# Two graph layers on one core: layer 1's attention turned partly by TensorE and partly by DMA

**Profile.** One profiled execution on the slowest core, in us unless ns is written; L12 is line 12 of the kernel. 1 busy time (PEld: TensorE's weight loads), 2 busy tenths in 40 slices (PEclk: granted clock), 3 DMA queues, 4 the chain that ended last, 5 costly groups with the idle time before them and its releaser, 6 DMA issues.

```text
span 855.3 us, 17732 instructions
## 1 busy us (share of the span) xinstructions
PE 827.0 (97%) x7139; PEld 714.2 (84%) x7139; DVE 788.1 (92%) x1009; ACT 760.6 (89%) x732; POOL 224.9 (26%) x446
## 2 busy tenths in 40 slices
PE   7489999999999999999999999999999999999997
PEld 7468888888998888889888888988888898888876
DVE  3999999999999999999999999999999999997865
ACT  2899999999999999999999999999999999998763
POOL 2033232323312233332223333222233321222100
PEclk9799999999999999999999999999999999999999
DMA  9999786666688766668866667886666678611000
GB/s 212 239 131 172 151 149 102 122 130 131 141 155 148 106 120 130 132 139 154 151 104 122 130 131 139 153 153 104 126 124 136 135 151 155 103 31 24 13 2 10
DMA packets 39969, 106.07 MB, mean 124 GB/s; under 512 B 11088, under 2 KB 23504, under 8 KB 32208
## 3 DMA queue, kind: packets, MB, share of 16 engines
q0 software_dynamic: 20864, 66.06, 53.5%
q1 hardware_dynamic: 18592, 38.80, 12.7%
q10 hardware_dynamic: 432, 0.07, 0.1%
HBM read 138.48 MB, written 2.10 MB: 164 GB/s over the span
## 4 chain that ended last, share of the span: by engine, by line
PE 83%; DVE 9%; ACT 4%; issue 2%; DMA 1%; POOLq 0%; POOL 0%; ACTq 0%; DVEq 0%
PE work L290 23%; PE sums L410 23%; PE sums L438 12%; PE work L381 6%; PE work L382 6%; PE work L386 6%; PE sums L439 6%; DVE att1T L996 2%; DVE att L908 2%; ACT att L677 1%; ACT att L634 1%; PE sums L444 1%; PE work L315 1%; ACT att L654 1%; ACT att0T L666 1%
## 5 line engine op out<-in xcount | busy, mean ns | idle before, releaser
L290 PE MATMUL work<-ident,att 128*128 128x128 f32 x2072 | 256.2, 275 | 14.0 <-DVE att L1098 12.6
L290 PEld LDWEIGHTS work<-ident,att 128*128 128x128 f32 x2072 | 233.6, 142 | 22.7 <-DVE att L1098 13.0
L410 PE MATMUL sums<-h_all,att0T 128*128 128x128 f32 x2048 | 244.2, 275 | 0.0
L410 PEld LDWEIGHTS sums<-h_all,att0T 128*128 128x128 f32 x2048 | 236.1, 192 | 0.1
L438 PE MATMUL sums<-k_parts,att1T 128*128 128x257 f16 x1024 | 182.3, 274 | 0.3 <-DVE att1T L996 0.2
L439 PE MATMUL sums<-k_parts,att1T 128*128 128x129 f16 x1024 | 177.3, 218 | 0.0
L996 DVE SCALAR_TENSOR_TENSOR att1T<-work,att1T 128x1024 f16<-128x1024 f32 x128 | 152.3, 1209 | 12.9 <-ACT att1T L687 12.8
L687 ACT ACTIVATE att1T<-work 128x1024 f16<-128x1024 f32 x127 | 129.4, 1029 | 27.9 <-PE work L290 27.9
L921 DVE SCALAR_TENSOR_TENSOR att<-att,cut 128x2048 f32<-128x2048 f32 x62 | 145.2, 2346 | 0.0
L672 ACT ACTIVATE att<-work 128x1024 f32<-128x1024 f32 x128 | 127.7, 1028 | 19.5 <-PE work L386 19.5
L960 DVE CUSTOM_DVE_ANT_0 att<-att,mask 128x2048 f32<-128x2048 f32 x62 | 141.3, 2282 | 2.0 <-ACT att L672 2.0
(11 more groups left out here) (123 smaller groups left out, 669.6 us busy)
## 6 DMA issues: line engine op xcount, KB each, us to landing
mask<-adj POOLq DMA_DIRECT2D x31, 1024.0 KB, 8.6
mask_zero<-zero_cols SPq DMA_DIRECT2D x29, 1024.0 KB, 5.0
mask_zero<-adj POOLq DMA_DIRECT2D x29, 1024.0 KB, 11.7
att<-x SPq DMA_DIRECT2D x4, 512.0 KB, 6.7
k_parts<-ks POOLq DMA_DIRECT2D x2, 1024.0 KB, 19.7
x_sb<-x SPq DMA_DIRECT2D x32, 64.0 KB, 2.8
out<-x SPq DMA_DIRECT2D x32, 64.0 KB, 4.8
mask<-adj POOLq DMA_DIRECT2D x2, 512.0 KB, 6.6
```

Of the source, the lines that this page charges most:

```text
L290: mm = pe.transpose(place[:, b * P:(b + 1) * P], source(c * PER + b), ident[:, :])
L410: mm = pe.matmul(acc0, att0T[:, k * P:(k + 1) * P], h_all[:, k, :], start=(k == 0), stop=(k == BLOCKS - 1))
```

**Old kernel.**

| | before |
|---|---|
| median of 3 runs | 854.62 us (854.02 to 854.94) |
| span of the profiled execution | 855.3 us |
| TensorE busy | 827.0 us, 97% |
| VectorE busy | 788.1 us, 92% |
| ScalarE busy | 760.6 us, 89% |
| GpSimd busy | 224.9 us, 26% |
| chain that ended last | TensorE 83%, VectorE 9%, ScalarE 4%, DMA 1% |
| DMA queues | software 66.06 MB, 53.5%; hardware 38.80 MB, 12.7% |
| VectorE, zero mask by tensor_scalar, 128x4096 bf16 | 1.22 us each |
| VectorE, zero mask by tensor_tensor (tiles 1, 2), 128x4096 bf16 | 2.28 us each |
| VectorE, cut 128x2048 and 128x1024 f32 in SBUF | 2.35 and 1.28 us each |
| VectorE, low part 128x1024 out of PSUM | 1.21 us each |
| VectorE, layer 1's two combining steps (`finish1`) | 0.35 us each |

**Task.**

```python
# N = 4096 nodes, D = 128; x [N, D] f32, adj [N, N] int32 (0 or 1)
def layer0(x, W, a, adj):                       # graph attention
    h = x @ W
    e = leaky_relu((h @ a_src)[:, None] + (h @ a_dst)[None, :], 0.2)
    valid = (adj > 0) & (h.sum(axis=1) != 0)[None, :]
    att = where(valid, softmax(where(valid, e, -1e9), axis=1), 0)
    L, top = valid.sum(axis=1), att.max(axis=1)
    attention = where(att >= 1e-4, att, 0) * L[:, None]
    attention = where((top > 1e-4)[:, None], attention, 0)
    return elu(h + attention @ h)

def layer1(q, ks, adj):                         # masked attention over keys ks [N, D]
    scores = leaky_relu(q @ ks.T, 0.2)
    return softmax(where(adj > 0, scores, -9e15), axis=1) @ ks

x = layernorm(x + layer0(x, W, a, adj))
out = layernorm(x + layer1(x, ks, adj))
```

**Change tried.**

- `turn1` now transposes only the first 12 of layer 1's 32 blocks, in two fills of 6. ScalarE copies them as float32 and TensorE multiplies them in float32 with `k_whole` (`sum_whole`).
- The other 20 blocks are split in SBUF before the transpose: ScalarE writes the float16 high part (`split_high`), VectorE the low part, in two pieces, over the place of the values just read (`low_part1`). SyncE issues three DMA transposes per tile, one for high and two for low, and TensorE multiplies a slot later, by three instructions per block (`sum_split`). Only the last tile has all its blocks turned by TensorE.
- The exponentials of both layers are one pass of 4096 columns, not two halves.
- The second load of the adjacency and the laying of zeros go; VectorE makes the zero mask by a `min` of two bfloat16 rows. There are 4 mask buffers, for 3.
- `finish1` has one combining step less, and x1 has three buffers.
- The PSUM slots are handed out by one list, and every engine's order is new, GpSimd's too.

```diff
-            def turn1(u, c, layer0):
-                pe.wait_ge(exp1, 2 * u + 1 + (c // 2 if u < TILES - 1 else c))
...
-                turn(work[:, (2, 0, 1, 2)[c], :], c, lambda b: att1[:, b * P:(b + 1) * P]).then_inc(turned1, 1)
-            def sum1(u, c):
...
-                    pe.matmul(acc, high1T[:, part], k_parts[:, k, 0:2 * D + 1], start=(k == 0), stop=False)
-                    mm = pe.matmul(acc[:, D:], low1T[:, part], k_parts[:, k, D:2 * D + 1], start=False, stop=(k == BLOCKS - 1))
+            def turn1(u, i):
+                blocks = fill_blocks(i)
+                pe.wait_ge(exp1, u + 1 if u < TILES - 1 else u + blocks[-1] // PER + 1)
+                wait_place("turn1", u, i)
+                into = place("turn1", u, i)
+                for n, b in enumerate(blocks):
+                    mm = pe.transpose(into[:, n * P:(n + 1) * P], att1[:, b * P:(b + 1) * P], ident[:, :])
+                mm.then_inc(turned1, 1)
+            def sum_whole(u, i):
+                pe.wait_ge(copied1, 2 * u + i + 1)
...
+                for k in fill_blocks(i):
+                    mm = pe.matmul(acc1, whole1T[:, k * P:(k + 1) * P], k_whole[:, k, :], start=(k == 0), stop=False)
+                mm.then_inc(summed1, 1)
+            def split_sum(blocks):
+                for b in blocks:
+                    k = b - WHOLE_BLOCKS
                     part = slice(k * P, (k + 1) * P)
+                    pe.matmul(acc1, high1T[:, part], k_parts[:, k, 0:D + 1], start=False, stop=False)
+                    pe.matmul(acc1[:, 0:D], high1T[:, part], k_parts[:, k, D + 2:], start=False, stop=False)
+                    mm = pe.matmul(acc1, low1T[:, part], k_parts[:, k, 0:D + 1], start=False, stop=(b == BLOCKS - 1))
                 mm.then_inc(summed1, 1)
+            def sum_split(u, i):
...
+                if i == 0:
+                    pe.wait_ge(high_turned, 16 * (u + 1))
+                pe.wait_ge(low_turned[i], 16 * (u + 1))
+                split_sum(range(WHOLE_BLOCKS + i * PIECE_BLOCKS, WHOLE_BLOCKS + (i + 1) * PIECE_BLOCKS))
```

SyncE's transposes, and its order in the steady slots:

```diff
+            def turn_high(u):
+                sp.wait_ge(high_ready, u + 1)
+                if u > 0:
+                    sp.wait_ge(summed1, 4 * u)
...
+                sp.dma_start_transpose(high1T.rearrange("p (b r) -> p b r", r=P), high1[:, :]).then_inc(high_turned, 16)
+            def turn_low(u, i):
+                sp.wait_ge(low1, 2 * u + (1 if i == 1 else 2))
+                if u > 0:
+                    sp.wait_ge(summed1, 4 * u)
...
+                sp.dma_start_transpose(low1T[:, piece(i)].rearrange("p (b r) -> p b r", r=P),
+                                       att1_halves[:, low_at(i)]).then_inc(low_turned[i], 16)
             def slot(t):
...
+                load_x(t)
+                turn_low(t - 1, 1)
+                turn_low(t - 1, 0)
+                turn_high(t - 1)
+                store(t - 3)
```

TensorE's order in the steady slots:

```diff
             def slot(t):
-                u, w = t - 1, t - 2
-                score(u, 3)
-                turn0(t, 0)
                 turn0(t, 1)
                 turn0(t, 2)
+                turn0(t, 3)
                 sum0(t, 0)
-                turn0(t, 3)
                 sum0(t, 1)
                 sum0(t, 2)
-                turn1(u, 0, True)
+                turn1(t - 1, 0)
                 sum0(t, 3)
-                turn1(u, 1, True)
-                if w >= 0:
-                    sum1(w, 2)
-                    sum1(w, 3)
-                turn1(u, 2, True)
-                turn1(u, 3, True)
-                sum1(u, 0)
+                sum_split(t - 2, 0)
+                sum_split(t - 2, 1)
+                turn1(t - 1, 1)
+                sum_whole(t - 1, 0)
                 turn_q(t)
-                sum1(u, 1)
-                for c in range(3):
-                    score(t, c)
+                sum_whole(t - 1, 1)
+                score(t, 0)
+                score(t, 1)
+                score(t, 2)
+                score(t, 3)
+                turn0(t + 1, 0)
```

ScalarE (the bend of layer 1 waits for the transposes that read the place it writes) and its order in the steady slots:

```diff
             def bend1(u, c):
                 act.wait_ge(scored, 4 * u + c + 1)
                 if u > 0:
-                    act.wait_ge(turned1, 4 * (u - 1) + c + 1)
...
+                    if (c + 1) * PER > WHOLE_BLOCKS:
+                        act.wait_ge(low1, 2 * u)
+                    for i in range(2):
+                        if low_at(i).start < 2 * (c + 1) * CHUNK and low_at(i).stop > 2 * c * CHUNK:
+                            act.wait_ge(low_turned[i], 16 * u)
...
+            def raise1(u):
                 act.wait_ge(bias1_ready, u + 1)
...
+                nc.scalar.activation(att1[:, :], att1[:, :], ACT.Exp, bias=bias1[u % 2][:, :]).then_inc(exp1, 1)
...
+            def split_high(u):
+                act.wait_ge(exp1, u + 1)
+                if u > 0:
+                    act.wait_ge(high_turned, 16 * u)
+                nc.scalar.activation(high1[:, :], att1[:, WHOLE_COLS:N], ACT.Copy, scale=LIFT).then_inc(high_ready, 1)
...
             def slot(t):
...
                 copy0(t, 1)
                 copy0(t, 2)
...
                 copy0(t, 3)
...
+                raise1(t - 1)
+                split_high(t - 1)
+                copy1(t - 1, 0)
                 elu_exp(t)
...
+                bend0(t + 2)
+                copy1(t - 1, 1)
                 q_high_part(t)
...
+                raise0(t + 2)
+                bend1(t, 0)
+                bend1(t, 1)
+                bend1(t, 2)
+                bend1(t, 3)
+                copy0(t + 1, 0)
```

VectorE:

```diff
             def zero_mask(f):
...
+                nc.vector.tensor_tensor(mask_zero[:, :], mask[f % MASKS][:, :], zero_cols[:, :],
+                                        ALU.min).then_inc(zero_masked, 1)
...
+            def low_part1(u, i):
+                dve.wait_ge(high_ready, u + 1)
+                if i == 0:
+                    dve.wait_ge(low1, 2 * u + 1)
+                nc.vector.scalar_tensor_tensor(att1_halves[:, low_at(i)], att1[:, piece_cols(i)], LIFT, high1[:, piece(i)],
                                                ALU.mult, ALU.subtract).then_inc(low1, 1)
...
             def slot(t):
...
+                offset1(t - 1)
+                zero_mask(t + 2)
+                threshold0(t + 1)
+                mask0(t + 2)
                 residual0(t)
...
+                low_part1(t - 1, 1)
                 elu(t)
...
+                finish1(t - 2)
                 normalise0(t)
...
+                low_part1(t - 1, 0)
                 q_low_part(t)
...
+                build_mask(t + 3)
+                cut(t + 1, 0)
+                cut(t + 1, 1)
+                mask1(t, 0)
+                mask1(t, 1)
+                normalise1(t - 3)
```

More of the change, by code:

```diff
@@ L43, in graph_layers @@
     QUARTER = N // QUARTERS
-    assert D == P and CHUNKS == 4 and TILES >= 4
+    WHOLE_BLOCKS = 2 * FILL_BLOCKS
+    SPLIT_BLOCKS = BLOCKS - WHOLE_BLOCKS
+    PIECE_BLOCKS = SPLIT_BLOCKS // 2
+    WHOLE_COLS = WHOLE_BLOCKS * P
+    SPLIT_COLS = SPLIT_BLOCKS * P
+    PIECE_COLS = PIECE_BLOCKS * P
+    LAST_SPLIT = [(b, min(b + PER, BLOCKS)) for b in range(WHOLE_BLOCKS, BLOCKS, PER)]
+    assert D == P and CHUNKS == 4 and TILES >= 4 and FILL_BLOCKS <= PER
     adj_rows = adj.rearrange("(t p) n -> t p n", p=P)
@@ L282, in _ @@
+            first_slots()
+            for t in range(5, TILES - 5):
                 slot(t)
+            last_slots()
             for p in range(2):
@@ L287, in _, with turn, wait_place @@
         def _(pe):
-            def turn(place, c, source):
+            def turn(into, c, source):
                 for b in range(PER):
-                    mm = pe.transpose(place[:, b * P:(b + 1) * P], source(c * PER + b), ident[:, :])
+                    mm = pe.transpose(into[:, b * P:(b + 1) * P], source(c * PER + b), ident[:, :])
                 return mm
+            def wait_place(kind, tile, c):
+                n = FILL_INDEX[kind, tile, c]
+                if n < SLOTS:
+                    wait_emptied(*(("d", 3), ("d", 2), ("z", 3))[n])
+                    return
+                before, of, part = FILLS[n - SLOTS]
+                if before == "turn0":
+                    pe.wait_ge(copied0, 4 * of + part + 1)
+                elif before == "k":
+                    pe.wait_ge(kT_low, part + 1)
+                elif before == "score":
+                    pe.wait_ge(bent1, 4 * of + part + 1)
+                elif part < 2:
+                    pe.wait_ge(copied1, 2 * of + part + 1)
+                else:
+                    pe.wait_ge(low1, 2 * of + part - 1)
             def wait_emptied(kind, i):
@@ L502, in early_slots @@
                 score(2, 2)
+                score(2, 3)
+                turn0(3, 0)
+                turn0(3, 1)
+                turn0(3, 2)
+                turn0(3, 3)
+                sum0(3, 0)
+                sum0(3, 1)
+                sum0(3, 2)
+                sum0(3, 3)
+                turn1(2, 0)
+                sum_split(1, 0)
+                sum_split(1, 1)
```

(68 more changed lines are left out.)

893 lines of the change are left out of this document (516 added, 377 removed).

**Effect.** Faster: a run takes 3.0% less time than it did.

The changed kernel takes 828.23 us (827.64 to 831.09, 4 runs); the kernel before, in the same series, 854.32 us. The ratio is 0.9697, 95% interval 0.9675 to 0.9718: 26 us or 3.0% less, where the prediction had 818 us. The profiled execution spans 825.8 us, and it is the shortest of the four; the one of the kernel before, with 855.3 us, is among the longer ones of that kernel (851.7 to 855.9 us on the core, over 27 executions beside the experiments). So the profiles differ by 29.5 us where the medians differ by 26.1.

The account below looks back on a forecast made before the run. TensorE, busy all 550 us, sets the 24.87 us period; -2.19 us and +0.66 us net -1.53 us a tile, -44 us over some 29 tiles. With some 8 us taken back, predicted 818 us, range 806 to 844.

Parts of the forecast that it names:

- TensorE's work per tile: TensorE's steady tile: 20 fewer transposes -2.19 us, 12 split products made float32 +0.66 us, net -1.53 us.
- The allowance for waits, start and end: Whole kernel: some 8 us taken back from the 44 us gain for waits, start and tail.
- That the other engines had to be relieved too: Steady period: VectorE goes from 24.0 to about 23.0 us, ScalarE from 23.2 to about 22.8, nearly keeping pace with TensorE.
- The DMA transposes as the risk: Layer 1's low part: transposes several times slower than a copy, about 3 us late every tile, about 895 us; slower overall 0.11.
- Relief of the DMA queues by dropping the second load of the adjacency: DMA queues: the second load of the adjacency with its zeros goes, which frees the queues; no separate size given.

**Why the prediction was right, and where it was off.**

The main cause: TensorE, the engine that set the period of 24.87 us, gets less to do in every tile. It transposes 44 blocks for 64, and the 20 others of layer 1 go through the DMA engines. The period fell to 23.66 us. Over 23 steady tiles that gave 26.8 us of the 29.5 us by which the profiled executions differ (26.1 us by the medians).

- **TensorE's work per tile: right, to 0.01 us.** The prediction took 20 transposes at 0.109 us each as the gain and 12 blocks turned from split to float32 products as the cost, net -1.53 us, 24.87 to 23.34 us. TensorE's groups of the changed kernel, added up from start to start, make 23.33 us. Each of a float32 block's two instructions costs 0.112 us with 129 columns, as with 128.
- **The allowance for waits, start and end: 8 us for some 18. This is the term that was mis-sized.** 854.6 us less 29 tiles at 1.53 us is 810.2 us, and the kernel took 828.2. Half of the 18 us is a wait that comes in every tile and had no term of its own: TensorE may write layer 1's new sums only when VectorE has combined the last tile's, which stand at the same place in PSUM, and only six transposes lie between. They take 0.66 us, VectorE's answer 0.90 us. With the slower first product behind it this makes 0.31 us a tile, 9 us in 29 tiles (an estimate). In the kernel before TensorE had no such gap. With 14, 12 and 10 blocks by TensorE the 0.90 us is the same. It is not the only limit: with the sums copied out at once the 0.24 us of waiting went, and the period fell by 0.04 us, since the next wait lies right behind.
- **That the other engines had to be relieved too: right.** In the kernel before, with 20 of 32 transposes simply left out, the period fell by 0.89 us for the 2.18 us taken from TensorE, since VectorE then was busy 99% of the time; it stayed at 23.98 us, above the changed kernel's 23.66. VectorE's step from four low parts out of PSUM (1.21 us) to two in SBUF (1.48 us, estimated 1.55) made the room.
- **The start: about 5 us of loss, a part of the 18.** VectorE's order placed the build of the fourth mask, whose load lands 14.4 us after its issue, in front of tile 0's elu, and VectorE stood for 2.91 us. With the load issued before GpSimd's wait and the build put later, the kernel took 825.24 us, 3 us less. The other 2 us are read from one execution each, and the start moves by as much between executions. Late loads of x account for about 1 us more.
- **The DMA transposes as the risk: they fit.** The prediction allowed about 7 us for the low part, and its main risk was transposes several times slower than a plain copy. The two pieces land 6.3 us after the first is issued, the second of them being issued 2.8 us later, and ScalarE needs it another 2.7 us later, for the bend of the fourth score chunk: room of 9.0 us, not 7. With each low transpose issued twice the kernel took 1058.64 us: 4.5 us a tile of waiting, and 2.5 us because TensorE's granted clock was 0.50 for some 6 us after it had stood idle.
- **Relief of the DMA queues by dropping the second load of the adjacency: no gain of its own is seen.** No steady wait of TensorE on a DMA stood in the kernel before: TensorE was busy for all of 550 us, at a DMA share of 0.72. The drop was not tried alone, as the zero mask's place in the order comes with it.

So the price of TensorE's work was sound, and no luck; that the time fell inside the range of 806 to 844 us, 10 us above the 818, is owed to the range's width, for the wait in every tile was in no term.

Further down the same road there is nothing: with 10 blocks by TensorE the kernel took 835.78 us, though its work should have fallen by about 0.3 us a tile. The period stayed at 23.65 us. One of the two transposes saved lay under VectorE's 0.90 us, which do not shrink, and the scores came 0.14 us late. Halving the zero mask, 22 us less of VectorE's busy time in 550 us, moved the period by 0.02 us. With 12 blocks, copying layer 1's sums out of PSUM at once took away the 0.24 us of waiting, but 0.20 us came back at the next float32 products; with 10 blocks the copy moved the wait to the first scores and the period to 23.96 us. What is left is argued and not shown: a ring of dependences from the last split product over VectorE's combining step and the query to the scores, with TensorE, VectorE and ScalarE each over 95% busy at 10 blocks; which link holds it behind the first stays open. The choice of 12 blocks stands between a rise by price on one side and this floor on the other. The best version found, 12 blocks with the fourth mask loaded early and x loaded before the store, takes 823.64 us.

**What to carry to other kernels.**

Where one engine is busy all the time, a steady period can be read off the chain and a change priced per tile, instruction by instruction. Take the price from starts over a whole group and look at its first instruction by itself: 1.41 us for 12 products looked like a dearer shape and was one slow start. Then ask of each accumulator who must read it before it is written again, and what work lies between: here 0.66 us of work stood before an answer of 0.90 us, in every tile. Before moving work off that engine look at what the next one has left: here 2.18 us taken from TensorE alone were worth 0.89 us. When orders of work are rewritten, read the first tiles separately, since an item waiting for a load in front of short ones cost 3 us here, with one engine idle and another behind it. And a wait of TensorE can cost twice: 4.5 us of waiting a tile became 7.0 us of period once the granted clock fell to 0.50.

**What the runs showed of the hardware.**

Some of GpSimd's instructions of one column became, in the mean, three to thirteen times longer. In the kernel before the reciprocal square root of a layernorm took 0.57 us; in the changed kernel layer 1's takes 4.73 us in all steady tiles. GpSimd's timeline of the changed kernel, then VectorE's at the same time:

```profile
407.72 1.57 POOL L1647 TENSOR_SCALAR var<-mv 128x1 f32<-128x1 f32 x1
409.37 4.73 POOL L1649 TENSOR_TENSOR rstd<-var,minus_half 128x1 f32<-128x1 f32 x1
414.21 0.36 POOL L1609 TENSOR_SCALAR neg<-top,node_parts 128x1 f32<-128x1 f32 x1
```

```profile
406.93 2.29 DVE L1144 TENSOR_TENSOR mask_zero<-mask,zero_cols 128x4096 bf16<-128x4096 bf16 x1
...
409.25 4.42 DVE L1154 CUSTOM_DVE_ANT_0 att<-mask_zero,d_all 128x4096 f32<-128x4096 bf16 x1
```

The two slow GpSimd instructions end just after a VectorE instruction with two operands in SBUF (409.2 and 413.7 us). In the kernel before, GpSimd ran at its usual 0.56 us beside a VectorE low part that reads PSUM (406.31 to 408.66 us):

```profile
406.44 0.56 POOL L1355 TENSOR_TENSOR rz<-z_sum,minus_one 128x1 f32<-128x1 f32 x1
```

The Trainium skill, "GPSIMD Engine Reference", section "Specifications", lists that GpSimd shares its SBUF interfaces with VectorE and contends with instructions that have two SBUF inputs; the trace agrees, with 0.56 us beside the PSUM reader against 4.73 us. It cost no time here: in the steady tiles no engine waited for these results, and with half of the zero mask left out GpSimd's busy time in 550 us was 331.38 us for 497.56 at the same period.

DMA transposes took more engine time per byte than copies: 0.64 MB landed in 5.1 us where 1 MB of a plain copy took 5.0, and the hardware queue's share of the 16 engines went from 12.7% for 38.80 MB to 32.4% for 49.82 MB. The Trainium skill, "Advanced Engine Details and Errata", section "X-Bar Transpose (TRN2)", says that transposes are as fast as regular DMAs on trn2. The measurement decides: at these sizes, from SBUF to SBUF, they ran at about 0.6 of the copy's rate (0.64/5.1 against 1.0/5.0 MB a us). SyncE alone spent 3.3 of the 5.1 us on the issue, so a part of the difference lies there.

TensorE's granted clock fell only in the kernel that made it wait. With the low transposes doubled it stood idle from 411.0 to 415.2 us in one tile; the clock was 1.00 up to 413.5 us and 0.50 from 414 to 420 us, and 16 transposes took 3.44 us for 1.75. The waits of the other versions left it at 1.00 through the steady stretch.
